# The first projection and the dilated attention of a decoder in one block, the row of maxima on ScalarE's queue

## The chip, the core and the metric

The kernel runs on one core of a Trainium2 chip. The metric is the device time of one execution in microseconds (us): 1810.17 us is the median of three runs before the change (1810.07 to 1810.32). The engines are TensorE (PE; PEld is its weight load), VectorE (DVE), ScalarE (ACT), GpSimd (POOL) and SyncE (SP); each works through its own instructions in order and waits on semaphores, and SP and ACT here also issue DMAs (SPq, ACTq).

## The reference

A two-layer decoder on 4 sequences of 512 tokens of width 256. The change lies in its first attention, which sees the tokens as 2 sequences of 1024, with 16 heads of 16 dimensions, and three branches of segment length `w` and dilation `r`: (128, 1), (256, 2), (512, 4).

```python
qkv = x @ c_attn_w + c_attn_b                 # then q, k, v through second weights
scores = einsum('bhsid,bhsjd->bhsij', qg, kg) # qg, kg: positions of one branch
scores = where(causal, scores, finfo.min)
p = exp(scores - m); s = p.sum(-1); o = einsum(p, vg) / s; lse = m + log(s)
...                                           # over the three branches:
wts = exp(L - L.max(0)); y = (wts * O).sum(0) / wts.sum(0)
x = layernorm(x + (y @ o_w + o_b))
```

With one maximum for each query and head over all branches, the three branches become one sum of exponentials: what has to be known before the first exponential is the row of these maxima.

## The kernel before

Tokens are worked in B = 4 batches of 512. `merged_weights` multiplies the two weight layers. Then come two blocks, each of which ends with a barrier of all engines.

`first_projection` (L419 to L505) makes q and k of every batch: `NM` = 4 products of 128 x 512 per batch, each from fp32 matmuls into its own bank (L448). ScalarE adds the bias and writes the fp16 high part (L463), VectorE the fp16 rest (L472), SP stores both to DRAM (`store`, L481), and `stacks.load` (L215) brings a batch back in another layout: 65 rows per head, four loads of 16 partitions each for q and for k, 2 MB in all. High and low parts have two buffers, so ScalarE's batch i waits for the stores of batch i - 2 (L460). Batch 0's values are made here too (L453, L476), stored and read back as `a_ve` (L401 to L417). SP's order: edges, store 0, load 0, store of values 0, store 1, load of values 0, load 1, store 2, store 3.

`dilated_attention` (L545 to L867) first finds batch 0's maxima in 28 units (`UNITS`; a unit is one of 7 column blocks of four heads): TensorE writes a masked score tile into one of two banks (L625, L629), VectorE reduces it (L813), and a bank is free again when it is reduced (L622). `first_branches`, `keep_first`, `last_branch` and `best` turn these into a row of 16 x 512 (`mt`), and SP sends it into the last partition of the q stack (L591). Every first score of a batch waits for that row (L652).

The main loop runs over steps s, 28 per batch. A step has on TensorE the scores of s (L656, L660), one or two maxima of the next batch (`max_units`, over the batch's first `MAX_STEPS` = 22 steps), and the weighted sum of step s - 3 (L673). On ScalarE it has the exponential (L789). Tables by step (`KEEP_AT`, `VALUES_AT` and so on) put the division, the output projection, the norm and the next batch's values (L724, L847) at fixed steps; the row is turned at steps 22 to 24. SP, after each row, stores and loads the next batch's values, and loads batch 3 and `ctxT` when a stack buffer is free. Of the three q stacks the second lies in the space of `ctxT`, so batch 1's row and loads read `ctxT` in the profile.

Of the kernel before, what the change touches and what calls it, by code (L numbers as in the profile page):

```python
# [418 lines left out]
def first_projection(nc, k, wq, wk, wv, bias, bv, q_dram, k_dram, stacks, values):  # L419

    NM = 2 * KD
    with Stage(nc) as ctx:
        hi = ctx.enter_context(nc.sbuf_tensor("a_hi", [P, 2, NM, SEQ], F16))
        lo = ctx.enter_context(nc.sbuf_tensor("a_lo", [P, 2, NM, SEQ], F16))
        ps = [ctx.enter_context(nc.psum_tensor(f"a_ps{j}", [P, SEQ], F32)) for j in range(NM)]
        pv = [ctx.enter_context(nc.psum_tensor(f"a_pv{j}", [P, SEQ], F32)) for j in range(TILES)]
        product_done = Signal(ctx, nc, "a_product_done", NM)
        hi_ready = Signal(ctx, nc, "a_hi_ready", NM)  # L430
        lo_ready = Signal(ctx, nc, "a_lo_ready", NM)
        v_done = ctx.semaphore("a_v_first_done")
        v_kept = ctx.semaphore("a_v_first_kept")
        ones_set = ctx.semaphore("a_ones_set")
        vx = values.wide
        stored = [Signal(ctx, nc, f"a_stored{n}", 16 * 2 * NM) for n in range(2)]
        block = ctx.enter_context(nc.Block())

        @block.tensor
        def _(pe):  # L440
            for i in range(B):
                cols = slice(i * SEQ, (i + 1) * SEQ)
                for j in range(NM):
                    w, m = (wq, j) if j < KD else (wk, j - KD)
                    if i >= 1:
                        pe.wait_ge(lo_ready.sem, lo_ready.at(i - 1, j + 1))
                    for c in range(KD):
                        last = pe.matmul(ps[j][:, :], w[:, c, m * P:(m + 1) * P], k["xT"][:, c, cols], start=(c == 0), stop=(c == KD - 1))  # L448
                    last.then_inc(product_done.sem, 1)
                for t in range(TILES if i == 0 else 0):  # L450
                    tok = slice(t * P, (t + 1) * P)
                    for c in range(KD):
                        last = pe.matmul(pv[t][:, 0:D], k["xT"][:, c, tok], wv[:, c, :], start=(c == 0), stop=(c == KD - 1))  # L453
                    last.then_inc(v_done, 1)

        @block.scalar
        def _(act):
            for i in range(B):
                if i >= 2:
                    act.wait_ge(stored[i % 2].sem, stored[i % 2].at(i // 2 - 1, 16 * 2 * NM))  # L460
                for j in range(NM):
                    act.wait_ge(product_done.sem, product_done.at(i, j + 1))
                    act.activation(hi[:, i % 2, j, :], ps[j][:, :], ACT.Identity, bias=bias[:, j:j + 1]).then_inc(hi_ready.sem, 1)  # L463

        @block.vector
        def _(dve):
            for t in range(TILES):
                dve.memset(vx[:, t, :, DH:2 * DH], 1.0).then_inc(ones_set, 1)
            for i in range(B):
                for j in range(NM):  # L470
                    dve.wait_ge(hi_ready.sem, hi_ready.at(i, j + 1))
                    dve.scalar_tensor_tensor(lo[:, i % 2, j, :], ps[j][:, :], bias[:, j:j + 1], hi[:, i % 2, j, :],  # L472
                                             ALU.add, ALU.subtract).then_inc(lo_ready.sem, 1)
                for t in range(TILES if i == 0 else 0):
                    dve.wait_ge(v_done, t + 1)
                    dve.tensor_tensor(vx[:, t, :, 0:DH], pv[t][:, 0:D].rearrange("p (h d) -> p h d", d=DH),  # L476
                                      bv[:, :].rearrange("p (h d) -> p h d", d=DH), ALU.add).then_inc(v_kept, 1)

        @block.sync
        def _(sp):  # L480
            def store(i):  # L481
                for j in range(NM):
                    dst = q_dram if j < KD else k_dram
                    rows = slice((j % KD) * P, (j % KD + 1) * P)
                    sp.wait_ge(hi_ready.sem, hi_ready.at(i, j + 1))
                    sp.dma_start(dst[0, rows, batch_cols(i)], hi[:, i % 2, j, :]).then_inc(stored[i % 2].sem, 16)
                    sp.wait_ge(lo_ready.sem, lo_ready.at(i, j + 1))
                    sp.dma_start(dst[1, rows, batch_cols(i)], lo[:, i % 2, j, :]).then_inc(stored[i % 2].sem, 16)

            for half in (0, 2, 1):  # L490
                stacks.set_edges(sp, k["edges"], half)
            store(0)
            sp.wait_ge(stored[0].sem, stored[0].at(0, 16 * 2 * NM))
            stacks.load(sp, 0)
            sp.wait_ge(ones_set, TILES)
            sp.wait_ge(v_kept, TILES)
            values.store(sp, 0)
            store(1)
            values.load(sp, 0)
            sp.wait_ge(stored[1].sem, stored[1].at(0, 16 * 2 * NM))  # L500
            stacks.load(sp, 1)
            store(2)
            store(3)
            for n in range(2):
                sp.wait_ge(stored[n].sem, stored[n].at(1, 16 * 2 * NM))  # L505

# [4 lines left out]
MAX_STEPS = 22  # L511
# [15 lines left out]
FIRST_BRANCHES_AT, KEEP_FIRST_AT, LAST_BRANCH_AT = MAX_STEPS, MAX_STEPS + 1, MAX_STEPS + 2  # L527
# [17 lines left out]
def dilated_attention(nc, k, w, stacks, values, wv, bv, wo, bo):  # L545


    with Stage(nc) as ctx:
# [8 lines left out]

        mx = sb("mx", [P, MAX_SLOTS, H], F16)
# [23 lines left out]
        v_done, v_kept = sig("v_done", 2), sig("v_kept", TILES)  # L582
        block = ctx.enter_context(nc.Block())

        @block.sync
        def _(sp):
            stacks.load(sp, 2)
            sp.dma_start(k["x"][:, :, :], w["x"]).then_inc(x_loaded, 16)
            for i in range(B):
                sp.wait_ge(m_best.sem, m_best.at(i, 2))  # L590
                sp.dma_start(stacks.q[i % 3][MAX_ROW:ROWS, :, :], mt[:, :]).then_inc(m_row[i % 2].sem, 16)  # L591
                if i == 1:
                    sp.wait_ge(t_done.sem, t_done.at(0, UNITS))
                    stacks.load(sp, 3)
                if i == 2:
                    sp.wait_ge(t_done.sem, t_done.at(1, UNITS))
                    sp.dma_start(k["ctxT"][:, :, :], w["ctxT"]).then_inc(ctx_loaded, 16)
                if i < B - 1:
                    sp.wait_ge(v_kept.sem, v_kept.at(i, TILES))
                    values.store(sp, i + 1)  # L600
                    if i >= 1:
                        sp.wait_ge(exp_read.sem, exp_read.at(i - 1, UNITS))
                    values.load(sp, i + 1)
            sp.wait_ge(ctx_loaded, 16)
# [11 lines left out]
        def _(pe):  # L616
            def maximum(i, u):
# [31 lines left out]
            def scores(s):  # L649
                i, g, j = s // UNITS, s % UNITS // BLOCKS, s % BLOCKS  # L650
                if s % UNITS == 0:
                    pe.wait_ge(m_row[i % 2].sem, m_row[i % 2].at(i // 2, 16))  # L652
# [30 lines left out]
            def turn_y(i, c):  # L683
                if c == 1:
                    pe.wait_ge(yT_kept.sem, yT_kept.at(i, 1))
                elif i >= 1:
                    pe.wait_ge(xT_ready.sem, xT_ready.at(i - 1, KD))
                if c == 0 and i < B - 1:
                    pe.wait_ge(v_kept.sem, v_kept.at(i, TILES))
                pe.wait_ge(y_kept.sem, y_kept.at(i, 2 * c + 2))  # L690
                for t in range(TILES):
                    last = pe.transpose(misc[:, t * P:(t + 1) * P], y[:, t, c * P:(c + 1) * P], k["ident"][:, :])
                last.then_inc(y_turned.sem, 1)
# [22 lines left out]
            def value(i, two):  # L716
                if two == 1:
                    pe.wait_ge(v_kept.sem, v_kept.at(i - 1, 2))
                elif i >= 2:
                    pe.wait_ge(xT_ready.sem, xT_ready.at(i - 2, KD))  # L720
# [6 lines left out]

            for half in range(3):
                stacks.wait_edges(pe, half)
            stacks.wait_loaded(pe, 0)  # L730
            pe.wait_ge(mx_set, 1)
            for u in range(UNITS):
                maximum(0, u)
            first_branches(0)
            last_branch(0)
            for s in range(LAST_STEP + 1):
# [14 lines left out]
                for i, two in each_task(VALUES_AT, s):  # L751
                    if i < B - 1:
                        value(i + 1, two)
# [9 lines left out]
        def _(act):  # L763
# [18 lines left out]

            keep_first(0)
            for s in range(LAST_STEP + 1):
# [15 lines left out]
                if i < B and u == KEEP_FIRST_AT:  # L800
                    keep_first(i)

        @block.vector
        def _(dve):
# [37 lines left out]
            def keep_values(i, two):  # L842
                if two == 0:
                    dve.wait_ge(values.stored[i - 1], 16)
                dve.wait_ge(v_done.sem, v_done.at(i - 1, two + 1))
# [3 lines left out]

# [1866 lines left out]
```

## Time and profile before

| | before |
|---|---|
| median of 3 runs, us | 1810.17 |
| the profiled execution, us | 1810.44 |
| its span, us | 1808.6 |
| TensorE busy over the span | 1447.9 us (80%) |
| VectorE busy | 876.9 us (48%) |
| ScalarE busy | 568.8 us (31%) |
| mean granted clock of TensorE | 0.864 |
| the two blocks, us from the span's start | 20 to 89, 89 to 368 |

Read: the span is the time from the first to the last instruction that the profile shows. A share of busy time is a mean over the whole decoder; the two blocks fill the first fifth of it. The granted clock is 1.0 at 2.4 GHz and 0.5 at 1.2 GHz.

### The profile page before, as it was taken

The page shows a single profiled execution, that of the slowest core. Times are in us where ns is not written, and L with a number is a line of the kernel's source. Part 1 is how long each engine was busy: PE and PEld are TensorE (multiplying, and loading weights), DVE is VectorE, ACT ScalarE, POOL GpSimd, SP SyncE. Part 2 cuts the span into 40 slices and gives each one's busy share as a digit, 9 for nine tenths or more (in the row PEclk, how much of TensorE's full clock was granted, in tenths as well). Part 3 has the DMA queues.
Part 4 walks back from the last instruction along what each step waited for, and adds up shares of the span by engine and source line. Part 5 has one row for each costly group of instructions (what it writes and reads, how often), then busy time and mean ns, then how long its engine had stood idle before and what let it go on. Part 6 is the DMA issues. An engine that isn't in the chain of part 4 may idle for free. (4 is left out here: it accounts for less than half of the span.)

```text
span 1808.6 us, 28472 instructions
## 1 busy us (share of the span) xinstructions
PE 1447.9 (80%) x9526; PEld 840.1 (46%) x9527; DVE 876.9 (48%) x2030; ACT 568.8 (31%) x1128; POOL 270.6 (15%) x236
## 2 busy tenths in 40 slices
PE   7188988769994059999983657998989969999997
PEld 4055655435553048787752442333424224444544
DVE  3064533224335634454459557675757143636353
ACT  2013333411113323333331311354545622212221
POOL 0020000000006723333127310000000010000000
PEclk9669888979995579999986766798989989999999
DMA  6953331020405734444233056204140040000000
GB/s 149 197 94 81 33 112 65 1 94 12 157 1 185 259 110 137 140 143 139 65 123 115 25 59 108 85 8 53 15 45 1 1 189 1 12 0 12 0 12 12
DMA packets 78545, 137.82 MB, mean 76 GB/s; under 512 B 9219, under 2 KB 57340, under 8 KB 77180
## 3 DMA queue, kind: packets, MB, share of 16 engines
q1 hardware_dynamic: 69628, 123.04, 26.9%
q0 software_dynamic: 3072, 8.39, 1.4%
q10 hardware_dynamic: 5760, 5.25, 0.8%
q8 instruction: 54, 0.88, 0.2%
q14 instruction: 31, 0.25, 0.1%
HBM read 94.06 MB, written 42.21 MB: 75 GB/s over the span
## 5 line engine op out<-in xcount | busy, mean ns | idle before, releaser
L2386 DVE CUSTOM_DVE_ANT_0 c_masked<-c_bank,c_masks 128x512 f32<-128x512 f32 x256 | 165.7, 690 | 75.2 <-PE c_bank L2262 74.4
L2362 ACT ACTIVATE c_probs<-c_score 128x512 f32<-128x512 f32 x256 | 145.5, 602 | 110.1 <-PE c_score L2291 103.2
L1575 PE MATMUL e_h<-e_xh,m_wh 128*128 128x128 f16 x640 | 128.8, 225 | 0.1
L1575 PE MATMUL e_h<-e_xl,m_wh 128*128 128x128 f16 x640 | 126.3, 221 | 0.0
L1575 PE MATMUL e_h<-e_xh,m_wl 128*128 128x128 f16 x640 | 126.1, 221 | 0.0
L813 DVE TENSOR_REDUCE a_mx<-a_max 128x4 f16<-128x512 f32 (+2 forms) x192 | 81.1, 465 | 91.2 <-PE a_max L629 90.7
L2262 PE MATMUL c_bank<-c_ks,c_qs 65*128 65x512 f16 x256 | 112.8, 446 | 7.5 <-PEq L47 5.6
L1627 ACT ACTIVATE e_hf<-e_h,e_b_in 128x128 f32<-128x128 f32 x320 | 91.5, 369 | 74.5 <-PE e_h L1575 74.3
L2579 DVE CAST f_high<-f_hf 128x512 bf16<-128x512 f32 x96 | 44.4, 463 | 144.7 <-ACT f_hf L2560 143.7
L789 ACT ACTIVATE a_probs<-a_score 128x512 f32<-128x512 f32 x112 | 66.9, 597 | 141.8 <-PE a_score L660 141.8
L2290 PE MATMUL c_score<-c_masks,ident 128*128 128x512 f16 x256 | 100.6, 393 | 12.0 <-DMA c_ks<-k_parts 11.4
L1586 PE MATMUL e_y<-m_wh,e_hh 128*128 x320 | 90.3, 282 | 19.9 <-issue 15.3
L2501 PE MATMUL f_bank<-f_high,f_wh 128*128 128x512 bf16 x256 | 97.1, 379 | 5.6 <-DVE f_low L2581 5.6
L2291 PE MATMUL c_score<-c_qs,c_ks 66*128 66x512 f16 x256 | 100.0, 391 | 0.0
L2560 ACT ACTIVATE f_hf<-f_bank,f_scale 128x512 f32<-128x512 f32 x64 | 44.0, 688 | 174.1 <-PE f_bank L2501 174.1
L2501 PE MATMUL f_bank<-f_low,f_wh 128*128 128x512 bf16 x256 | 97.0, 379 | 0.0
L2501 PE MATMUL f_bank<-f_high,f_wh_late 128*128 128x512 bf16 x256 | 97.0, 379 | 0.0
L2501 PE MATMUL f_bank<-f_low,f_wh_late 128*128 128x512 bf16 x256 | 97.0, 379 | 0.0
L1586 PE MATMUL e_y<-m_wh,e_hl 128*128 x320 | 90.0, 281 | 0.0
L1586 PE MATMUL e_y<-m_wl,e_hh 128*128 x320 | 90.0, 281 | 0.0
L1680 DVE CAST e_hh<-e_hf 128x512 f16<-128x512 f32 x80 | 36.3, 454 | 103.1 <-ACT e_hf L1627 103.0
L625 PE MATMUL a_max<-causal,ident 128*128 128x512 f16 x112 | 52.8, 471 | 38.9 <-DVE a_mx L850 38.5
(368 smaller groups left out, 2948.3 us busy)
## 6 DMA issues: line engine op xcount, KB each, us to landing
g_raw<-in_moe_w SPq DMA_DIRECT2D x32, 512.0 KB, 4.4
e_raw<-in_ffn_w SPq DMA_DIRECT2D x32, 352.0 KB, 3.4
ffn_high<-e_raw_high SPq DMA_DIRECT2D x32, 176.0 KB, 1.9
ffn_low<-e_raw_low SPq DMA_DIRECT2D x32, 176.0 KB, 2.0
f_wl<-ffn_low SPq DMA_DIRECT2D x1, 5632.0 KB, 23.1
x_slots<-x_zeros SPq DMA_DIRECT2D x1, 5120.0 KB, 16.4
e_xt<-x_slots SPq DMA_DIRECT2D x40, 128.0 KB, 2.0
y_slots<-e_y ACTq DMA_DIRECT2D x40, 128.0 KB
```

Source lines behind the costliest of these rows:

```text
L625: pe.matmul(bank[:, :], k["ident16"][:, :], k["causal"][:, :], start=True, stop=False, skip_group_check=True)
L789: act.activation(probs[:, s % PROBS, :, :].rearrange("p m c -> p (m c)"), score[s % SCORE_BANKS][:, :], ACT.Exp).then_inc(exp_done.sem, 1)
L813: last = dve.tensor_reduce(mx[:, max_slot(j, h), h:4 * g + 4:step], s[:, first::step, :], AX.X, ALU.max)
L1575: last = pe.matmul(hb[half * GROUPS + g][:, n * P:(n + 1) * P], weights(ws, base + (c * HID + hc * P), P), xs[:, half, c * P:(c + 1) * P], ...
L1586: last = pe.matmul(yb[half][:, 0:D], hs[:, half, hc * P:(hc + 1) * P], weights(ws, base + (W_IN + hc * D), D), start=(hc == 0 and hs is hh ...
L1627: last = act.activation(hf[:, half, hc * P:(hc + 1) * P], hb[half * GROUPS + g][:, n * P:(n + 1) * P], ACT.Gelu, bias=b_in[:, bass.ds(e_at ...
L2262: pe.matmul(banks[u % MAX_BANKS][:, :], stacks.q[half][0:MAX_ROW, h, t * P:(t + 1) * P], stacks.kk[half][0:MAX_ROW, h, :], start=True, sto ...
L2290: pe.matmul(out, k["ident16"][:, :], mask_k[:, kt, :], start=True, stop=False)
L2291: last = pe.matmul(out, stacks.kk[half][0:ROWS, h, kt * P:(kt + 1) * P], stacks.q[half][0:ROWS, h, :], start=False, stop=True)
L2362: act.activation(probs[:, n % 2, h, :], score[p % SCORE_BANKS][:, :], ACT.Exp).then_inc(exp_done.sem, 1)
L2386: dve.tensor_tensor_reduce(masked[:, u % 2, :], banks[u % MAX_BANKS][:, :], mask_q[:, t, :], 1.0, MASKED, ALU.add, ALU.max, mx[:, t, h:h + ...
L2501: last = pe.matmul(out, stationary, moving, start=first and n == 0, stop=last_one and n == len(pairs) - 1)
```

## The change

The two functions become one block, `dilated_attention`; the barrier between them goes.

- High and low parts live in the tile `x` until x itself is loaded, which SP now does after batch 0's row is found. Products use three score banks and one `u` bank; values use `misc`.
- TensorE projects batches 0 to 2, with batch 0's values between. Batch 3's four projections and batch 1's values stand among the first maxima, one ahead of every four units; VectorE's low parts and value additions stand at the same places.
- Values are made two batches ahead instead of one (`value(i + 2)` in batch i).
- SP's order: store 0, load 0, store 1, load 1, store of values 0, store 2, load of values 0, store 3, store of values 1, then behind batch 0's row x, values 1 and load 2.
- ScalarE issues the row (`send_row`) itself, for later batches at step 24; `MAX_STEPS` falls from 22 to 20, and with it the steps of the row's turns.

```diff
-MAX_STEPS = 22
+MAX_STEPS = 20
...
+FIRST_BRANCHES_AT, KEEP_FIRST_AT, LAST_BRANCH_AT, SEND_ROW_AT = MAX_STEPS, MAX_STEPS + 1, MAX_STEPS + 2, MAX_STEPS + 4
+QK_TILES = 2 * KD
+MAXIMA_EACH = 4
...
+        parts = k["x"][:, :, :].bitcast(F16)
+        hi, lo = parts[:, 0:2 * QK_TILES, :], parts[:, 2 * QK_TILES:4 * QK_TILES, :]
...
+        product = score + u_bank[0:1]
...
+            store(0)
+            wait_stored(0)
+            stacks.load(sp, 0)
+            store(1)
+            wait_stored(1)
+            stacks.load(sp, 1)
...
+            values.store(sp, 0)
+            store(2)
+            values.load(sp, 0)
+            store(3)
...
+            values.store(sp, 1)
+            sp.wait_ge(m_best.sem, m_best.at(0, 2))
+            sp.dma_start(k["x"][:, :, :], w["x"]).then_inc(x_loaded, 16)
+            values.load(sp, 1)
             stacks.load(sp, 2)
...
+            for b in range(1, B):
+                sp.wait_ge(m_best.sem, m_best.at(b, 2))
+                if b + 1 < B:
+                    sp.wait_ge(v_kept.sem, v_kept.at(b + 1, TILES))
+                    values.store(sp, b + 1)
+                sp.wait_ge(t_done.sem, t_done.at(b - 1, UNITS))
...
@@ PE
+            for i in range(B - 1):
+                for j in range(QK_TILES):
+                    project_in(i, j)
+                if i < 2:
+                    value(0, i)
...
             for u in range(UNITS):
+                if u % MAXIMA_EACH == 0:
+                    turn = u // MAXIMA_EACH
+                    if turn < QK_TILES:
+                        project_in(B - 1, turn)
+                    elif turn < QK_TILES + 2:
+                        value(1, turn - QK_TILES)
+                if u == 0:
+                    stacks.wait_loaded(pe, 0)
                 maximum(0, u)
...
@@ ACT
+            def send_row(i):
+                act.wait_ge(m_best.sem, m_best.at(i, 2))
+                act.dma_start(stacks.q[i % 3][MAX_ROW:ROWS, :, :], mt[:, :]).then_inc(m_row[i % 2].sem, 16)
+
+            for i in range(B):
+                if i >= 2:
+                    act.wait_ge(stored[i % 2].sem, stored[i % 2].at(i // 2, 0))
+                for j in range(QK_TILES):
+                    act.wait_ge(product_done.sem, product_done.at(i, j + 1))
+                    act.activation(hi[:, i % 2 * QK_TILES + j, :], product[j][:, :], ACT.Identity,
+                                   bias=bias[:, j:j + 1]).then_inc(hi_ready.sem, 1)
             keep_first(0)
+            send_row(0)
...
@@ DVE
             for u in range(UNITS):
+                if u % MAXIMA_EACH == 0:
+                    turn = u // MAXIMA_EACH
+                    if turn < QK_TILES:
+                        low(B - 1, turn)
+                    elif turn < QK_TILES + 2:
+                        keep_values(1, turn - QK_TILES)
                 maximum(0, u)
...
-                    if i < B - 1:
-                        keep_values(i + 1, two)
+                    if i + 2 < B:
+                        keep_values(i + 2, two)
```

## Rows read from the trace of the kernel before

**Rows 1.** windows by stage: busy us (count) per engine, granted clock, DMA share, GB/s

```profile
20.00:62.00 42.00, 31.16 (x80) 15.12 (x80) 13.63 (x24) 11.96 (x17) 0.00 (x0) 0.91 0.82 156
62.00:89.00 27.00, 0.00 (x0) 0.00 (x0) 0.72 (x2) 0.00 (x0) 0.00 (x0) 0.50 1.06 182
89.00:123.00 34.00, 28.54 (x153) 15.57 (x154) 22.23 (x51) 0.57 (x1) 7.05 (x4) 0.50 0.75 125
123.00:168.00 45.00, 44.10 (x484) 28.53 (x485) 23.35 (x58) 17.15 (x30) 2.19 (x1) 0.96 0.07 25
```

**Rows 2.** waits of PE, 89 to 360 us: releaser, us, times, longest

```profile
PE a_max L625 <- DVE a_mx L850: 38.5, 1, 38.5
PE a_score L656 <- DMA a_qs<-a_mt: 12.6, 3, 5.2
PE a_score L656 <- DMA ctxT<-a_mt: 6.7, 1, 6.7
```

**Rows 3.** timeline, first block: start, us, engine, line, operation [idle <-releaser]

```profile
20.11 3.67 PE L448 MATMUL a_ps<-xT,wq 128*128 128x512 f32 x8 [1.21 <-PEq L47]
...
22.11 0.69 ACT L463 ACTIVATE a_hi<-a_ps,qk_bias 128x512 f16<-128x512 f32 x1 [0.75 <-PE a_ps L448]
...
22.83 0.75 DVE L472 SCALAR_TENSOR_TENSOR a_lo<-a_ps,qk_bias,a_hi 128x512 f16<-128x512 f32 x1 [1.54 <-ACT a_hi L463]
...
33.24 0.59 SPq L220 DMA_DIRECT2D a_qs<-q_parts  x1
...
38.50 0.52 SPq L401 DMA_DIRECT2D v_wide<-a_v_wide  x1
...
59.27 2.42 ACT L463 ACTIVATE a_hi<-a_ps,qk_bias 128x512 f16<-128x512 f32 x4 [14.14 <-DMA k_parts<-a_lo]
```

**Rows 4.** 2 us windows around TensorE's last projections (columns as rows 1)

```profile
50.00:52.00 2.00, 1.27 (x3) 0.20 (x2) 0.00 (x0) 0.00 (x0) 0.00 (x0) 1.00 1.15 112
52.00:54.00 2.00, 0.00 (x0) 0.00 (x0) 0.00 (x0) 0.00 (x0) 0.00 (x0) 1.00 1.01 298
54.00:56.00 2.00, 0.00 (x0) 0.00 (x0) 0.00 (x0) 0.00 (x0) 0.00 (x0) 0.70 1.06 391
```

**Rows 5.** timeline, end of the first maxima to the first score

```profile
115.05 1.76 DVE L813 TENSOR_REDUCE a_mx<-a_max 128x1 f16<-128x128 f32 x8 [0.27 <-PE a_max L629]
...
120.81 0.53 SPq L591 DMA_DIRECT2D a_qs<-a_mt  x1
...
122.94 0.61 PE L656 MATMUL a_score<-causal_t,ident 128*128 128x512 f16 x1 [2.94 <-DMA a_qs<-a_mt]
```

**Rows 6.** timeline, unit costs in the loop and its first change of batch

```profile
126.57 0.69 DVE L813 TENSOR_REDUCE a_mx<-a_max 128x4 f16<-128x512 f32 x1 [1.01 <-PE a_max L629]
...
152.70 1.89 PE L724 MATMUL a_misc<-wv,xT 128*128 128x256 f32 x8
...
167.82 0.68 DVE L823 TENSOR_TENSOR a_mt<-a_max,a_mrow 16x512 f16<-16x512 f32 x1
...
173.82 0.54 SPq L591 DMA_DIRECT2D ctxT<-a_mt  x1
...
177.90 0.61 PE L656 MATMUL a_score<-causal_t,ident 128*128 128x512 f16 x1 [6.73 <-DMA ctxT<-a_mt]
...
191.53 0.38 PE L656 MATMUL a_score<-causal_t,ident 128*128 128x512 f16 x1
...
192.88 0.39 PE L656 MATMUL a_score<-causal_t,ident 128*128 128x512 f16 x1
```

**Rows 7.** timeline, the second and third change of batch

```profile
242.80 0.61 PE L656 MATMUL a_score<-causal_t,ident 128*128 128x512 f16 x1 [5.20 <-DMA a_qs<-a_mt]
...
306.94 0.61 PE L656 MATMUL a_score<-causal_t,ident 128*128 128x512 f16 x1 [4.48 <-DMA a_qs<-a_mt]
...
319.03 0.38 PE L656 MATMUL a_score<-causal_t,ident 128*128 128x512 f16 x1
```

**Rows 8.** the tile y_slots: DMA issues on ACT's queue, ns min/median/max

```profile
L1633 ACTq DMA_DIRECT2D y_slots<-e_y x40: 338/338/961, 669.3 to 930.8; - x40
```

More of the change, by code:

```diff
@@ L417, in load @@
             sp.dma_start(ve[:, 6, heads, :], src).then_inc(done, 16)
[L419 to L505, printed above, removed]
@@ L586, in _, with store @@
         def _(sp):
-            stacks.load(sp, 2)
[L588 to L593, printed above, removed]
+            def store(i):
+                for j in range(QK_TILES):
+                    dst, n = (q_dram if j < KD else k_dram), i % 2 * QK_TILES + j
+                    rows = slice((j % KD) * P, (j % KD + 1) * P)
+                    sp.wait_ge(hi_ready.sem, hi_ready.at(i, j + 1))
+                    sp.dma_start(dst[0, rows, batch_cols(i)], hi[:, n, :]).then_inc(stored[i % 2].sem, 16)
+                    sp.wait_ge(lo_ready.sem, lo_ready.at(i, j + 1))
+                    sp.dma_start(dst[1, rows, batch_cols(i)], lo[:, n, :]).then_inc(stored[i % 2].sem, 16)
@@ new lines, in wait_stored @@
+            def wait_stored(i):
+                sp.wait_ge(stored[i % 2].sem, stored[i % 2].at(i // 2 + 1, 0))
+            for half in (0, 1, 2):
+                stacks.set_edges(sp, k["edges"], half)
+            store(0)
[4 more added lines that the diff above has]
+            stacks.load(sp, 1)
+            sp.wait_ge(ones_set, TILES)
+            sp.wait_ge(v_kept.sem, v_kept.at(0, TILES))
+            values.store(sp, 0)
@@ L616, in _, with project_in @@
         def _(pe):
+            def project_in(i, j):
+                w, m = (wq, j) if j < KD else (wk, j - KD)
+                if i >= 1:
+                    pe.wait_ge(lo_ready.sem, lo_ready.at(i - 1, j + 1))
+                for c in range(KD):
+                    last = pe.matmul(product[j][:, :], w[:, c, m * P:(m + 1) * P], k["xT"][:, c, i * SEQ:(i + 1) * SEQ],
+                                     start=(c == 0), stop=(c == KD - 1), skip_group_check=True)
+                last.then_inc(product_done.sem, 1)
             def maximum(i, u):
@@ L751, in _ @@
                 for i, two in each_task(VALUES_AT, s):
-                    if i < B - 1:
-                        value(i + 1, two)
+                    if i + 2 < B:
+                        value(i + 2, two)
                 for i, kk in each_task(TURN_X_AT, s):
@@ L801, in _ @@
                     keep_first(i)
+                if i < B and u == SEND_ROW_AT:
+                    send_row(i)
         @block.vector
```

59 lines of the change are left out of this document (39 added, 20 removed).

## The prediction

> **What bounds the kernel now.** I read the stretches first, then the waits, then the instructions in order of time. The change touches only the first 368 us of the 1808.6 us span, so what counts is which wait ends last there. In [rows 1] TensorE has no matmul at all from 62 to 89 us while the DMA engines are full, then works from 89 to 123 us at a granted clock of 0.50 (the 1.2 GHz level); later the loop over batches keeps it 98% busy (44.10 of 45 us) at 0.96. [Rows 2] name the rest: one wait of 38.5 us ahead of the first maximum, then four of the scores for the row of maxima, 12.6 us in three and 6.7 us in one; the first of the four, 2.94 us at 122.94, opens the loop [rows 5]. So the stretch up to 89 us is bound by transfers in SP's queue, the next by TensorE and VectorE in turn at the low clock, and the loop by TensorE, with a hole at each change of batch. VectorE, ScalarE and GpSimd have room in all three.
>
> **Why the first hole is there.** In the old first block batch 3's products reach ScalarE only when the stores of batch 1 have landed: that is the activation at 59.27 with 14.14 us idle, released by a k_parts store [rows 3]. SP's queue ahead of it is: loads of batch 0 from 33.24, the store of values at 38.50, the stores of batch 1. The loads move 2 MB at about 112 GB/s until about 52.3 us (eight windows from 36 to 52, the last of them in [rows 4]); then the queue reaches 391 GB/s [rows 4]. After 59 us SP still loads batch 1 and stores batches 2 and 3, and the block's end waits for the last store; TensorE has been done with all projections but the last four since about 51 us.
>
> **Term 1, the first maxima.** The new block needs for them only batch 0's loads (landed about 52.5) and, on VectorE, the low half of batch 3's first product, which stands ahead of the first reduction in VectorE's order and needs batch 1's stores landed. The store of values (1 MB, 2.7 to 2.9 us at the rate above) has gone behind the loads of batch 1, so that landing moves from 59.27 to 56.4. Activation 0.69 and low half 0.75 [rows 3] give a first reduction at 57.9, which also frees the first bank. TensorE has meanwhile made two maxima and stood from about 54 us, so it starts low: after its old stop at 51.3 the clock read 1.00, then 0.70 [rows 4], then 0.50 [rows 1].
>
> Per turn of four maxima TensorE now has a projection first. Eight matmuls take 3.67 us [rows 3], one projection is four, so 1.8 us at full clock and 3.6 at half. A step of score, maximum and weighted sum is 1.35 us at full clock (191.53 to 192.88) [rows 6], so a maximum is 0.45, or 0.9 at half. A reduction is 0.69 [rows 6]. One turn at full clock: projection 1.8, activation 0.69, low half 0.75, two reductions 1.4 before the bank of the fourth maximum is free, that maximum 0.45, hand-overs 0.4: 5.5 us. At half: projection 3.6, 0.69, 0.75, one reduction 0.7, two maxima 1.8, hand-overs 0.2: 7.7. A turn with two tiles of values has 1.89 us of matmuls [rows 6] and one VectorE addition pair of about 0.75 instead: 4.9 or 7.1. The last turn has neither: VectorE's two left-over reductions and four slow ones (1.76 us for two units [rows 5]) make 5.4.
> Turn 0 ends on TensorE at 57.9 + 0.7 + 1.8 = 60.4. I take turn 1 at 7.1 (clock rising on the way), turns 2 and 3 at 5.5, 4 and 5 at 4.9, the rest 5.4: 60.4 + 7.1 + 11.0 + 9.8 + 5.4 = 93.7. All at full clock from turn 1 it is 92, all at half 60.4 + 23.1 + 14.2 + 5.4 = 103. I take the upper clock because the projections are long unbroken work, as in the old block, which ran at 1.00 up to their end [rows 4]; the rows nearest to the other end are the old maxima, which stayed at 0.50 to their end [rows 1]. The old ones ended at 115.05 + 1.76 = 116.8 [rows 5]. Gain 23.1 us, bounds 13.8 and 25.
> From there to the first score the path is old: turns, row, landing, 122.94 - 116.8 = 6.1 us [rows 5]. The row's own 2.13 us from issue to first score (120.81 to 122.94) can become 4.08 where x (2 MB), now issued at the same moment from SP, shares the engines; 4.08 is the row of batch 1, which landed behind loads of values [rows 6]. The old row shared nothing. Price 0 to 2, taken 1; the ScalarE issue is bounded by 0.34 us, the shortest issue on its queue [rows 8], and nothing behind it is due. **Term 1: 23.1 - 1 = 22 us.**
> Covers: values of batch 0 go out after batch 1's loads (57 to 75 us), land near 79, are loaded by about 88, and are due three scores after 100. If they were late each us would count. The same landing at 79 releases VectorE's second addition of values, due about 80. x lands near 107, and what was added to it is due at step 37 of the loop, 37 x 1.35 = 50 us in. The loads of batch 1 (18 us from 56.4) and of batch 2 (behind x and values, about 129) are due at 100 and 148.
>
> **Term 2, the row at a change of batch.** At the first one the maxima row was ready at 167.82 + 0.68 = 168.5, but SP was waiting for and issuing the transfer of values and issued the row only at 173.82; TensorE stood 6.73 us to 177.90 [rows 6]. At the next two it stood 5.20 and 4.48 [rows 7]: 16.4 us together. With 20 steps instead of 22 the row is ready two steps (about 2 us) earlier, near the end of step 23, and ScalarE issues it behind step 24's exponential and copy, about 2.8 us ahead of the first score that needs it (steps 25 to 27 at 0.9 to 1.3 us). Landing 2.13 to 4.08 as above: 0 to 1.3 us stand, taken 0.7 each. What else waits is small: ScalarE's wait finds the row ready, and the next exponential is late by the issue, 0.34 to 0.55 us, covered by three banks of scores. SP's store of values now starts beside the row, which is the upper bound's case. Saved 16.4 - 2.1 = 14.3, bounds 12.5 and 16.4.
> Behind the long holes TensorE ran at 1.2 GHz: from 177.90 to 191.53, 13.6 us for five steps, six maxima and one set of turns [rows 6]; at the full clock five steps of 1.35, one more maximum of 0.45 and turns of 0.5 take 7.7. The second change repeats it (13.6 us), the third runs 306.94 to 319.03 [rows 7] for seven steps without maxima, about 7.3 at full clock. Saved 5.9 + 5.9 + 4.8 = 16.6, if the hole stays short; in the two us after TensorE's old stop the clock still read 1.00 [rows 4].
> The Trainium skill, DMA: Bandwidth & Descriptors, "Issuing engines are not separate DMA queues", says that DMAs of all issuers interleave on the same 16 engines, and a second issuer saves only sequencer time. The 5.3 us between row ready and row issued are just such time, so the trace agrees; were its saving "usually small" here too, the second rival below would hold.
>
> **Term 3, values moved.** Batch 1's values leave the loop, so one batch of three loses two calls, 1.89 us each [rows 6], in a loop bound by TensorE: 3.7 us saved; their cost in the maxima's turns is in term 1. The two fewer steps move maxima, not their number: taken 0, bounds 0.5 lost and gained. The removed barrier is inside term 1. One more: the loop's own start. It came up from 0.50 within about 3.4 us at 122.94, but at the other starts in 12 to 13.6 us; a slow rise at the new first score costs up to 5, taken 0.
>
> **Sum.** 22 + 14.3 + 16.6 + 3.7 = 56.6, say 57. The profiled execution took 1810.44 us, 0.27 above the median of 1810.17, so 1753.8 on the profile and 1753 us against the median.
>
> **Rivals.** (a) The low clock stays through the maxima, and the loop starts slowly: 9.3 us lost in term 1, 5 in the start, 1 us more on the first row: 1768. For it: the old maxima never rose. Against: dense projections between them. 25%. (b) The row gains nothing by its own queue, because it lands late beside the store of values: holes of 4 us and the low clock behind them come back, 31 us lost: 1784. For it: the 4.08 us landing beside transfers. Against: 2.13 alone, and that store is 1 MB, 2.8 us. 8%. (c) Slower: TensorE falls low at the new first score and the denser steps (1.4 maxima each) never lift it. A step at half clock takes 2.4 us (13.6 less turns 0.9 and a maximum 0.9, over five) against 1.35, 0.44 us lost in each us, so from 130 us of such a loop on the 57 are gone. Three batches and the last, whose steps take 1.5 for 0.9 [rows 7], would cost 28 x 1.05 x 3 + 28 x 0.6 = 105 us: 1858. Against it: every start in the trace rose within 13.6 us. 3%. (d) The change doesn't do what it says: the reductions wait behind a landing much later than 56.4, the maxima overlap no transfer. If they began at 75 us, behind batch 1's loads, 18 us are lost: 1771. 6%.
>
> **How the numbers follow.** The forecast has 55%, 1747 to 1760: its best end is 25 + 16.4 + 16.6 + 3.7 + 0.8, about 63 us. What lies beyond has 3%. Case (a) reaches 1771 with its rows at their late bound and takes in (d). The range is 1746 to 1772; outside stay (b), (c) and odds. Some 0.2%, 3.6 us, is about what a measurement of this kernel can tell from no change. Faster 0.95, same 0.01, slower 0.04.
>
> **What would show it.** Batch 3's first activation near 56 us; the first reduction near 58; the last of the first maxima between 92 and 103 us, with the granted clock there deciding; the first score near 100; the waits of scores for the row under 1.5 us at three batch changes and the clock near 1.0 across them; batch 2 the shortest of the three. It is wrong if values or x come late, if a hole of several us remains, or if the low clock spreads over the loop.

## The result, and the profile after

The changed kernel takes 1756.84 us (median of 4 executions, 1753.87 to 1766.97) against 1810.24 for the kernel before: a ratio of 0.9712, 95% interval 0.9673 to 0.9752. The profiled execution took 1753.87 us, its span is 1752.1 at a mean granted clock of 0.887. The forecast was 1753 us, a gain of 57; by the medians the gain is 53.4.

Windows by stage, changed kernel (columns as in [rows 1]); the first two answer to [rows 1]:

```profile
19.00:57.00 38.00, 30.65 (x84) 15.18 (x85) 13.91 (x25) 10.14 (x14) 0.00 (x0) 0.86 0.77 124
57.00:89.00 32.00, 24.58 (x157) 14.64 (x156) 21.29 (x53) 2.06 (x3) 0.00 (x0) 0.96 1.04 212
89.00:100.00 11.00, 1.97 (x14) 0.94 (x12) 1.36 (x2) 0.57 (x1) 0.00 (x0) 0.56 0.88 315
100.00:145.00 45.00, 41.07 (x424) 26.68 (x423) 22.52 (x56) 13.49 (x23) 9.30 (x4) 0.92 0.54 82
```

The 27 us without a matmul are gone: from 57 to 89 us TensorE does the first maxima at 0.96 while the DMA engines are as full as before (share 1.04 for 1.06). But a new gap stands from 89 to 100 us (1.97 us of work), and the loop behind it is not full either (41.07 of 45 us). The waits of PE, 20 to 320 us, answer to [rows 2] and name both:

```profile
PE a_score L618 <- DMA a_qs<-a_mt: 9.6, 2, 8.4
PE a_max L585 <- DVE a_mx L803: 9.6, 10, 2.7
PE a_misc L675 <- ACT x L376: 7.4, 2, 6.0
PE a_max L585 <- DMA a_ks<-k_parts: 4.7, 1, 4.7
PE a_max L589 <- issue: 3.1, 1, 3.1
```

The 38.5 us ahead of the first maximum are 4.7 (the loads of batch 0) plus 9.6 in ten pieces beside VectorE. Four waits of scores (19.3 us) are two: 8.4 at the first score, 1.2 at the second change. "issue" means that TensorE waited for nothing that the profile shows. The timeline at those places (the first four lines answer to [rows 3, 5], the last two to [rows 7]):

```profile
53.59 0.69 ACT L768 ACTIVATE x<-a_score,qk_bias 128x512 f16<-128x512 f32 x1 [8.03 <-DMA k_parts<-x]
55.05 1.28 DVE L803 TENSOR_REDUCE a_mx<-a_max 128x4 f16<-128x512 f32 x2
57.47 3.04 PE L573 MATMUL a_score<-xT,wq 128*128 128x512 f32 x4
87.08 1.68 DVE L803 TENSOR_REDUCE a_mx<-a_max 128x1 f16<-128x128 f32 x8 [0.17 <-PE a_max L589]
92.07 0.34 SPq L539 DMA_DIRECT2D x<-in_x  x1
92.07 0.62 ACTq L761 DMA_DIRECT2D a_qs<-a_mt  x1
99.62 0.58 PE L618 MATMUL a_score<-causal_t,ident 128*128 128x512 f16 x1 [8.36 <-DMA a_qs<-a_mt]
119.82 0.38 PE L589 MATMUL a_max<-a_ks,ctxT 65*128 65x128 f16 x4 [3.08 <-issue]
205.21 0.51 ACTq L761 DMA_DIRECT2D a_qs<-a_mt  x1
210.16 0.39 PE L618 MATMUL a_score<-causal_t,ident 128*128 128x512 f16 x1 [1.23 <-DMA a_qs<-a_mt]
```

The first row of maxima (16 KB) leaves ScalarE's queue in the same moment as x (2 MB) leaves SyncE's, and TensorE can start only 7.55 us later; before it was 2.13 [rows 5]. The DMA issues of 85 to 135 us (KB each, us to landing) say the same of the transfers themselves:

```profile
x<-in_x SPq DMA_DIRECT2D x1, 2048.0 KB, 8.6
...
a_qs<-a_mt ACTq DMA_DIRECT2D x1, 16.0 KB, 7.4
```

The first scores of the four batches and the start of the next stage (GpSimd's clearing of x_zeros) place the gain. All runs below are in this table, with these five starts of the profiled execution in us; the time is the median, the ratio that to the kernel before on the same chip, in the same group of runs. Three executions far outside the rest (2472 us of the kernel before, 4756 of the changed kernel again, 3528 of load 2 late) are left out of the ratios and move these medians by less than 0.2 us.

| kernel | score 0 | batch 1 | batch 2 | batch 3 | next stage | time us | ratio (95%) |
|---|---|---|---|---|---|---|---|
| before | 122.94 | 177.90 | 242.80 | 306.94 | 367.85 | 1810.24 | 1 |
| changed | 99.62 | 152.97 | 210.16 | 259.76 | 317.24 | 1756.84 | 0.9712 (0.9673 to 0.9752) |
| changed, again | 101.30 | 154.82 | 212.96 | 262.56 | 318.54 | 1759.34 | 0.9706 (0.9671 to 0.9741) |
| x behind the first row | 99.12 | 153.38 | 209.85 | 265.55 | 321.53 | 1750.72 | 0.9650 (0.9613 to 0.9686) |
| rows by SyncE | 95.75 | 148.22 | 202.54 | 252.14 | 308.10 | 1747.92 | 0.9655 (0.9620 to 0.9691) |
| load 2 late | 101.57 | 150.79 | 207.19 | 259.54 | 316.91 | 1753.57 | 0.9676 (0.9640 to 0.9712) |
| before, row by ScalarE | 122.80 | 175.73 | 239.41 | 299.74 | 361.29 | 1803.02 | 0.9961 (0.9948 to 0.9975) |
| 22 steps | 100.52 | 154.17 | 217.87 | 271.00 | 328.60 | 1769.50 | 0.9778 (0.9761 to 0.9795) |
| no interleaving | 94.83 | 141.28 | 197.10 | 254.31 | 310.29 | 1750.04 | 0.9659 (0.9640 to 0.9678) |
| first row by SyncE | 96.25 | 150.31 | 206.64 | 256.24 | 312.20 | 1752.15 | 0.9670 (0.9645 to 0.9694) |
| rows by SyncE, 22 steps | 96.13 | 146.50 | 200.19 | 249.60 | 305.57 | 1745.62 | 0.9647 (0.9630 to 0.9665) |
| values behind the maxima | 94.78 | 141.23 | 197.01 | 254.18 | 311.67 | 1747.49 | 0.9648 (0.9629 to 0.9667) |
| both edits | 92.66 | 139.08 | 193.39 | 242.99 | 298.95 | 1738.31 | 0.9606 (0.9589 to 0.9622) |
| both edits, 18 steps | 92.14 | 137.71 | 191.28 | 240.53 | 297.97 | 1737.88 | 0.9603 (0.9586 to 0.9621) |

Of the 56.6 us between the two profiled executions (1810.44 and 1753.87) the first score gives 23.3 (some 1.1 of them because the whole block starts earlier, at 18.93), the four batches 27.3, and the rest of the span 5.9. That rest, from the next stage's start to the end, is 1440.75 us before and 1434.86 after; over all runs here it lies between 1434.6 and 1441.5 whatever was edited, so the 5.9 are scatter and not the change's.

### The profile page after: what moved, and what is told of

It is laid out like the page before. It is cut to its first block and busy times, and to the rows that moved or that the text cites. A ratio compares the mean times of both kernels' runs of the same rounds, so it can differ in the third digit from the quotient of the medians.

```text
span 1752.1 us, 28452 instructions
## 1 busy us (share of the span) xinstructions
PE 1427.0 (81%) x9526; PEld 828.9 (47%) x9527; DVE 875.4 (50%) x2030; ACT 568.6 (32%) x1128; POOL 269.0 (15%) x236
## 3 DMA queue, kind: packets, MB, share of 16 engines
q0 software_dynamic: 3072, 8.39, 1.4%
## 5 line engine op out<-in xcount | busy, mean ns | idle before, releaser
L2299 PE MATMUL c_score<-c_masks,ident 128*128 128x512 f16 x256 | 100.7, 393 | 11.4 <-DMA c_ks<-k_parts 10.8
L2311 PE MATMUL c_u<-c_probs,c_ve 128*32 128x512 f32 x512 | 72.4, 640 | 2.7 <-ACT xT L161 2.7
```

Source lines behind the costliest of these rows:

```text
L2299: pe.matmul(out, k["ident16"][:, :], mask_k[:, kt, :], start=True, stop=False)
L2311: last = pe.matmul(u_bank[32 * m:32 * m + 32, :], ve[:, kt, 4 * g + m, :], probs[:, kt % 2, m, :], start=(kt == 0), stop=(kt == TILES - 1) ...
```

## Experiments

The theory after the result: the first row is late because it shares the DMA engines with x; the holes at the changes of batch closed because nothing stands ahead of the row any more; the stall at 116.7 comes with the loads of batch 2's stack. The rivals stand in each expectation. The first four ran on one chip, with the changed kernel among them as their base.

**The changed kernel again.**

> The changed kernel as it is, for its spread and as the base for the other runs of this chip. If the stall of TensorE inside one maximum of batch 0 (3.1 us at 116.7, releaser 'issue') comes from the loads of the stack of batch 2 that are under way then, it stands here again, at the same instruction within a few us, and the median is near 1756 with a spread above 3 us. If that stall was an accident of one execution, it is gone and the profiled time is 3 to 6 us lower.

The stall stood again, 3.12 us at 121.68 on the same line, L589, and so did the wait for the first row (8.39 us). All but one of its executions lay between 1757.1 and 1760.6 us. Both losses belong to the program, not to one execution. The wait for the row at the second change varies between executions: it is 2.11 us here and was 1.23 in the first profile, with the clock at 1.00 behind it in both. The lines of this run:

```profile
121.68 0.38 PE L589 MATMUL a_max<-a_ks,ctxT 65*128 65x128 f16 x4 [3.12 <-issue]
...
212.96 0.39 PE L618 MATMUL a_score<-causal_t,ident 128*128 128x512 f16 x1 [2.11 <-DMA a_qs<-a_mt]
```

**x behind the first row.**

```diff
             sp.wait_ge(m_best.sem, m_best.at(0, 2))
+            sp.wait_ge(m_row[0].sem, m_row[0].at(0, 16))
             sp.dma_start(k["x"][:, :, :], w["x"]).then_inc(x_loaded, 16)
```

> SyncE waits for the first row of maxima to land before it sends x (2 MB), the values of batch 1 and the stack of batch 2. Theory (the row is late because its 16 descriptors share the DMA engines with x): the row lands in 2.1 to 2.5 us instead of 7.4, the first score comes near 94.5 instead of 99.6, TensorE's clock stays above 0.50 for part of 90 to 104 us, and the whole is 5 to 8 us faster than the changed kernel: about 1749. Rival (ScalarE's queue itself is slow to start this DMA): the row still takes about 7 us, the first score stays near 99.6, and the whole is the same or up to 2 us slower because x and values come later.

The row's line of the DMA issues in this run:

```profile
a_qs<-a_mt ACTq DMA_DIRECT2D x1, 16.0 KB, 2.2
```

2.2 us from the same queue of the same engine, so it was x (and the loads of values behind it), not ScalarE's queue, that cost 5.2 us. The median fell by 8.6 us. The first score came at 99.12 and not near 94.5, and the clock still read 0.50 from 94 to 104 us, so a row that lands early does not lift the clock by itself. The profiled execution was the slowest of the five (1758.85): the first maximum started at 53.57 instead of 51.20, as the loads of batch 0 landed later, the row left at 96.82 instead of 92.07, and behind a wait of 2.08 us at the second change the clock read 0.50 from 214 to 222 us.

**Rows by SyncE.** SyncE sends each row straight behind its wait for it, ahead of x and of the store of values; ScalarE sends none.

```diff
             sp.wait_ge(m_best.sem, m_best.at(0, 2))
+            send_row(sp, 0)
             sp.dma_start(k["x"][:, :, :], w["x"]).then_inc(x_loaded, 16)
...
                 sp.wait_ge(m_best.sem, m_best.at(b, 2))
+                send_row(sp, b)
                 if b + 1 < B:
```

> All four rows of maxima are issued by SyncE, straight behind its wait for them and ahead of x and of the store of values; the rest is the changed kernel. Theory (own queue is what closed the holes at the changes of batch; my term 2 by its first name): holes of 4 to 6 us and a clock of 0.50 behind them come back, about 25 us lost, some 1775 to 1785. Rival (what closed them is that nothing stands ahead of the row any more: the transfer of values that SyncE issued first in the old loop is gone from in front of it, and two steps fewer): waits at the changes stay under 1.5 us, the first row lands in about 2.1 us ahead of x, first score near 94.5, and the whole is 4 to 8 us faster than the changed kernel, about 1750.

The rival held, and by more than it said: 11.4 us faster than the changed kernel, no execution of the one within the range of the other (1747.3 to 1752.2). The timeline of the second change:

```profile
197.40 0.68 DVE L811 TENSOR_TENSOR a_mt<-a_max,a_mrow 16x512 f16<-16x512 f32 x1 [0.67 <-PE a_max L602]
198.10 0.54 SPq L521 DMA_DIRECT2D a_qs<-a_mt  x1
...
198.68 0.58 SPq L401 DMA_DIRECT2D v_wide<-a_v_wide  x1
...
202.54 0.39 PE L623 MATMUL a_score<-causal_t,ident 128*128 128x512 f16 x1
```

The row is issued 0.02 us after it is ready, 0.58 us ahead of the store of 1 MB, and the score waits for nothing. The same queue with the right order does better than a queue of its own. x, 0.60 us behind the first row, does not hold it up either: 2.1 us. The first score still waits 3.05 us for it, and the clock reads 0.50 from 95 to 101 us.

**Load 2 late.**

```diff
             values.load(sp, 1)
+            sp.wait_ge(t_done.sem, t_done.at(0, 14))
             stacks.load(sp, 2)
```

> SyncE waits for the 14th score of batch 0 before it issues the loads of batch 2's stack. Theory (TensorE's stall of 3.1 us at 116.7 is a fetch of its own instructions that stands behind these loads): the loads fall near 118 to 140 us, the stall is gone from 116.7 and comes back, if at all, at the first fetch inside the new window; batch 0 is up to 4 us shorter if no fetch falls there, about 1752. Rival (the stall belongs to that instruction or to the low clock of the loop's start): it stays at the same maximum of batch 0, and the time is the same.

Windows of 116 to 120 us, the changed kernel first, then this one:

```profile
116.00:120.00 4.00, 0.92 (x10) 0.52 (x10) 0.51 (x1) 1.07 (x2) 0.00 (x0) 1.00 1.12 124
```

```profile
116.00:120.00 4.00, 4.00 (x55) 2.41 (x54) 2.37 (x4) 2.03 (x4) 0.00 (x0) 1.00 0.02 4
```

With the loads moved to 124 us and later no stall of over 1.2 us is left; batch 0 is 49.2 us instead of 53.5, the median 5.8 us lower. The loads cause the stall, directly or by what they delay. That it is TensorE's fetch of instructions is argued only: the trace has one "instruction" packet of 16 KB between 116 and 120 us, but it also has one inside the moved loads, and there TensorE lost nothing that stands out. In the kernel without interleaving, further down, one lands between 112 and 116 us beside the same loads, and TensorE is busy throughout (5.00 of 5 us from 110 to 115 and from 115 to 120). So such a packet beside the loads is not enough for a stall, and the cause stays open. The Trainium skill, Runtime: NRT & Kernel Launch, "Instruction fetch mechanics", says that each engine fetches its program in such blocks by DMA and that crossing one is mostly hidden; if the stall is one, it was not hidden beside full DMA engines.

**The kernel before with the row by ScalarE, and the changed kernel with 22 steps.** They part the own queue from the two fewer steps; ScalarE's SEND_ROW_AT is four steps behind the last maximum in both.

```diff
             for i in range(B):
-                sp.wait_ge(m_best.sem, m_best.at(i, 2))
-                sp.dma_start(stacks.q[i % 3][MAX_ROW:ROWS, :, :], mt[:, :]).then_inc(m_row[i % 2].sem, 16)
...
+                if i < B and u == SEND_ROW_AT:
+                    send_row(i)
```

> The kernel before with one thing changed: the four rows of maxima are issued by ScalarE (four steps after the last maximum) instead of SyncE; 22 steps stay. Theory (what held the row was SyncE's wait for and issue of the transfer of values ahead of it): the first change issues the row near 169 instead of 173.8 us, TensorE waits 0.5 to 2 us at each change instead of 6.7, 5.2 and 4.5, the clock stays near 1.0 where the wait is under 2 us, and the whole takes 1778 to 1790, some 20 to 32 us less than the kernel before; the first score stays near 123. Rival (without the two fewer steps, or beside the store of values, the row lands late all the same): waits of 4 us or more remain with the low clock behind them, 1800 to 1810.

```diff
-MAX_STEPS = 20
+MAX_STEPS = 22
```

> The changed kernel with the maxima of the next batch spread over 22 steps instead of 20, so the row is sent two steps later. Theory (two steps fewer are needed beside the own queue): waits of 1.5 to 4 us for the row at all three changes and the low clock behind them, 10 to 20 us lost against the changed kernel, 1767 to 1777. Rival (the row has time to spare even at 22): waits at the changes under 1.5 us and the same time as the changed kernel, 1755 to 1760.

The own queue alone gave 0.9961, some 7 us of the 20 to 32 expected. Timeline of the first change in the kernel before with the row by ScalarE:

```profile
169.91 0.37 SPq L408 DMA_DIRECT2D a_ve<-v_wide  x1
170.25 0.53 ACTq L783 DMA_DIRECT2D ctxT<-a_mt  x1
170.32 2.45 SPq L413 DMA_DIRECT2D a_ve<-v_wide  x4
...
175.73 0.61 PE L654 MATMUL a_score<-causal_t,ident 128*128 128x512 f16 x1 [4.02 <-DMA ctxT<-a_mt]
```

The row leaves 3.6 us earlier than before (173.82 [rows 6]), in the middle of the load of values, and takes 5.4 us to land. Waits of 4.02, 3.98 and 3.15 us remain, with the clock at 0.50 behind them. With 22 steps the changed kernel lost about 12 us, as the theory had it, though the third wait is shorter than it said: waits of 1.83, 2.65 and 0.67, and behind the first of them, in 4 us windows:

```profile
154.00:158.00 4.00, 3.83 (x26) 2.15 (x27) 0.69 (x1) 0.95 (x2) 0.00 (x0) 0.50 1.14 132
158.00:162.00 4.00, 4.00 (x34) 2.01 (x32) 1.38 (x2) 0.84 (x2) 0.00 (x0) 0.50 1.13 116
162.00:166.00 4.00, 4.00 (x29) 2.32 (x28) 1.38 (x2) 1.35 (x3) 0.00 (x0) 0.50 1.13 117
166.00:170.00 4.00, 4.00 (x31) 2.61 (x33) 0.78 (x2) 0.91 (x2) 0.00 (x0) 0.50 1.13 120
170.00:174.00 4.00, 4.00 (x45) 2.52 (x39) 2.22 (x5) 1.37 (x3) 0.00 (x0) 0.92 1.06 243
```

A wait of 1.83 us was followed by some 16 us at the lower level, where TensorE was busy all the time.

**Rows by SyncE with 22 steps**, the same edit of the steps on the kernel with SyncE's order.

> All rows by SyncE as before in the changed kernel, with 22 steps instead of 20. Theory (SyncE's order saves at the changes only what the row lost beside the store, some 2 us of landing; the two steps are a second, separate margin): waits of 0.5 to 2.5 us at the changes, with the low clock behind one or two of them, 1752 to 1764. Rival (the order of SyncE's queue is all that counts): the same as with 20 steps, 1747 to 1750.

The theory fell: no wait for a row at any change, and 0.9647 against 0.9655 with 20 steps. The two steps are worth about 12 us where ScalarE sends the row beside a store, and nothing where SyncE sends it ahead.

**The first row alone by SyncE.**

```diff
             sp.wait_ge(m_best.sem, m_best.at(0, 2))
+            sp.dma_start(stacks.q[0][MAX_ROW:ROWS, :, :], mt[:, :]).then_inc(m_row[0].sem, 16)
             sp.dma_start(k["x"][:, :, :], w["x"]).then_inc(x_loaded, 16)
...
-            send_row(0)
```

> The changed kernel with the first row alone issued by SyncE, straight ahead of x; the other three rows stay with ScalarE. Theory (a row beside a large transfer of another queue lands late, wherever it is): first score near 95.7 as with all rows by SyncE, but 1 to 2 us of wait for the row at the second change, beside the store of values, and in some runs a low clock behind it: 1749 to 1755, 1 to 6 us slower than with all rows by SyncE (1747.9). Rival (only the first row suffered): 1747 to 1749.

First score at 96.25, a wait of 1.97 us at the second change, 1752.15 us: as the theory had it, though its five executions (1744.5 to 1756.3) reach down to the rival's, and its interval overlaps that of all rows by SyncE.

**No interleaving.** Batch 3's projections ahead of all first maxima; batch 1's values behind them, while the row lands.

```diff
+            for turn in range(QK_TILES):
+                project_in(B - 1, turn)
             for u in range(UNITS):
...
                 maximum(0, u)
             first_branches(0)
             last_branch(0)
+            for two in range(2):
+                value(1, two)
```

> The changed kernel with batch 3's four projections all ahead of the first maxima, and the values of batch 1 behind them, instead of one of each per four maxima. Theory (the projections between the maxima hide VectorE's reductions and keep the clock up): the maxima start near 67 us, run at the low clock in turn with VectorE as in the kernel before (28 us), end near 95 and the first score comes near 102 to 106 us; 3 to 7 us slower than the changed kernel, 1760 to 1765. Rival (all that counted was that the first maxima no longer stand behind the old block's transfers): the maxima end near 89 and the time is within 2 us of the changed kernel.

Neither held: faster than the changed kernel. Windows, the changed kernel first, then this one:

```profile
57.00:88.00 31.00, 24.39 (x153) 14.45 (x151) 20.53 (x50) 2.06 (x3) 0.00 (x0) 0.96 1.08 219
88.00:94.00 6.00, 1.78 (x12) 1.00 (x12) 2.11 (x6) 0.57 (x1) 0.00 (x0) 0.70 0.72 218
94.00:104.00 10.00, 4.38 (x26) 3.01 (x27) 1.38 (x2) 1.19 (x2) 3.22 (x2) 0.50 0.96 365
```

```profile
57.00:88.00 31.00, 27.89 (x145) 15.62 (x146) 22.52 (x52) 0.57 (x1) 0.00 (x0) 0.50 1.10 216
88.00:94.00 6.00, 5.08 (x12) 3.54 (x12) 0.76 (x2) 0.00 (x0) 0.00 (x0) 0.50 0.09 30
94.00:104.00 10.00, 10.00 (x115) 6.55 (x113) 6.26 (x11) 4.18 (x7) 0.00 (x0) 0.96 0.75 270
```

The back-to-back maxima run at 0.50 throughout, and still the row is sent at 87.54 instead of 92.07. It also lands alone, in 2.2 us, as SyncE sends x only behind these values. The matmuls for values fill the wait for it (two calls, 3.78 and 3.65 us), and the loop starts at 0.96 instead of 0.50: batch 0 takes 46.5 us instead of 53.4 (3.1 of the difference are the stall of the changed kernel, which is absent here). What it has left is the second change, a wait of 1.46 us with the clock at 0.50 behind it (batch 2 takes 57.2 us).

**Values behind the maxima**, with the projections between them as in the changed kernel.

> The changed kernel with one projection of batch 3 per four maxima as it is, and only the two tiles of values of batch 1 moved behind the maxima, into the wait for the first row; the rows stay with ScalarE, and SyncE sends x behind these values, so the first row lands with nothing beside it. Theory (what made the loop start well without interleaving is TensorE's work while the row lands, not the place of the projections): first score near 92 to 95, granted clock above 0.9 within 2 us of it, batch 0 in 46 to 49 us, 1747 to 1752. Rival (the back-to-back maxima made the difference): clock 0.50 at the first score for 4 us or more and 1755 to 1760.

As the theory had it: 94.78, a clock of 1.00 from 94 to 104 us, 46.5 us for batch 0. So the place of the projections makes no difference that these runs can tell (0.9648 against 0.9659), and the work beside the landing row is what counts. The row is sent here at 89.54: of the 4.5 us by which it left earlier without interleaving, some 2.5 come with moving the values alone.

The two kernels also show the same maxima at either level of the clock, with no projection between them; the kernel without interleaving first:

```profile
72.00:77.00 5.00, 5.00 (x28) 2.54 (x27) 4.00 (x11) 0.00 (x0) 0.00 (x0) 0.50 1.08 269
```

```profile
75.00:80.00 5.00, 4.09 (x35) 2.23 (x35) 4.77 (x14) 0.00 (x0) 0.00 (x0) 1.00 1.04 356
```

Two maxima take 1.89 us at 0.50 (72.98 to 74.87), where TensorE is busy all the time, and 1.47 at 1.00 (75.22 to 76.69), where VectorE sets the pace. Twice the clock takes off a fifth, since VectorE's reductions bound the pair from below.

**Both edits together**: values behind the maxima and no interleaving, rows by SyncE.

> Both single edits that gained, together: batch 3's projections all ahead of the first maxima and batch 1's values behind them, while the row lands; and all rows by SyncE, ahead of x and of the store of values. Theory (each takes away a different loss: the values fill the wait for the first row, so that the loop starts at the full clock; SyncE's order keeps the later rows ahead of the stores): first score near 94.8, clock 1.00 from there, no wait above 0.7 us at the changes, the block ends near 301 and the whole takes 1738 to 1743. Rival (the two gains are the same one, or the later x and load of batch 2's stack bring a new wait): 1746 to 1752.

The theory held: 1738.31 us, 0.9606 (0.9589 to 0.9622), below the changed kernel's interval. Against rows by SyncE alone, where the first row lands in the same 2.1 us, the first score is 3.1 us earlier and batch 0 takes 46.4 us instead of 52.5 (1.2 of that is a stall with no releaser). So the work beside the landing row gains apart from how fast the row lands. Windows at its four first scores, all at the full clock:

```profile
92.00:94.00 2.00, 2.00 (x20) 1.46 (x19) 1.02 (x3) 0.60 (x1) 0.00 (x0) 1.00 0.62 238
139.00:141.00 2.00, 2.00 (x32) 1.24 (x25) 0.69 (x1) 1.02 (x2) 0.00 (x0) 1.00 0.42 111
193.00:195.00 2.00, 2.00 (x29) 1.11 (x29) 0.51 (x1) 1.19 (x2) 0.00 (x0) 1.00 0.75 190
243.00:245.00 2.00, 2.00 (x31) 1.06 (x28) 0.00 (x0) 1.39 (x3) 0.00 (x0) 1.00 0.00 0
```

The same with 18 steps:

> As the first of this call, with the maxima of the next batch spread over 18 steps instead of 20. Theory (with SyncE's order nothing is late at 20 any more): the same time within 2 us. Rival (the rows still land just in time, and two more steps of room save the rest of the waits or the low clock behind them): 2 to 5 us faster. Denser steps that starve ScalarE's exponentials would make it 2 us or more slower.

1737.88 us: the same, as the theory had it.

## Why the prediction came out, and where it didn't

**The sum agreed partly by offset.** 56.6 us were forecast and 56.6 lie between the profiled executions, but made up otherwise: 23.3 for 22 at the first score, 27.3 for 34.6 in the batches (holes 14.3, clock 16.6, values 3.7), and 5.9 of scatter elsewhere. That the total came out to a few tenths of a us is luck: the batches gave 7.3 us less than forecast, and the first score and the scatter made up for it. By the medians the gain is 53.4.

**The first hole** was read rightly. Batch 3's first activation came at 53.59 (56.4 forecast), the first reduction at 55.05 (57.9), 1.1 us of that from the earlier start.

**The turns of maxima** were forecast somewhat too slow: they took 6.25, 5.15 and 5.15 us for 7.1, 5.5 and 5.5, though the first with values took 5.4 for 4.9. The last reduction ended at 88.76 instead of 93.7, 4.9 us early. The upper clock came as taken (1.00 from 60 us on), but it was worth less than the forecast made of it. Back to back, without projections and values between, all maxima ran at 0.50 and the row was still sent 4.5 us earlier; some 2.5 of these came with the values moved alone, the rest with the projections. By the two maxima that took 1.89 us at 0.50 and 1.47 at 1.00, the lower level costs 28 maxima about 6 us (an estimate); yet with the values behind, both orders reach the first score together (94.83 and 94.78). What the interleaved order would have taken at 0.50 no run shows, so the price of rival (a) stays open.

**The row beside x** is the term that missed: 0 to 2 us, taken 1, was 7.4 instead of 2.1, so 5.3. The bound came from a row that landed in 4.08 us behind the tail of a load of values; x (2 MB) starts together with the row. The experiment with x behind the row shows that the delay goes with x; that its length makes the difference to 4.08 us is argued.

**The start price** of the loop was taken at 0 with 5 as its bound. The clock stood at 0.50 from the landing wait to about 104 us, and the stall of 3.1 us at 116.7 with a clock of 0.64 in the four us behind it was in no term. Batch 0 gained 1.6 us where the hole of 6.73 at its end was to go. By batch, terms 2 and 3 make 6.0, 10.4, 13.4 and 4.8 us; the batches gained 1.6, 7.7, 14.5 and 3.4. Part of what batches 1 and 3 lack is a short stretch at the lower level that no term had: 0.50 from 197 to 199 us behind a wait of 0.86 us, and from 282 to 284 behind one of 1.39.

```profile
196.37 3.59 PE L688 MATMUL a_misc<-wv,xT 128*128 128x256 f32 x8 [0.86 <-DVE a_v_wide L837]
...
281.26 0.87 PE L675 MATMUL a_misc<-ident,x 128*128 128x128 f32 x4 [1.39 <-ACT x L376]
```

**The holes at the changes** closed as forecast: 0, 1.23 and 0 us with the clock at 1.00 across, the waits under 1.5 us in this profile (the second change waited 2.11 us in the other one); batch 2 was the shortest of the full loops (49.6). But the remedy was named wrongly. The step rightly saw SyncE's transfer of values between row ready and row issued; it took ScalarE's queue as what ends that. In the kernel before this queue alone gave some 7 us, and in the changed kernel it costs about 10 (11.4 by the medians, 9 by the ratios), most of it at the first row: with that row alone by SyncE the ratio is 0.9670, with all four 0.9655. What freed the row, by the code and the kernel with rows by SyncE, is that values are now projected one batch earlier, so that their store can stand behind the row (this was not tried on the kernel before, whose values are due too soon for that order). The two steps fewer make up for the row's slow landing beside the store; with SyncE's order 20 and 22 steps are equal within the noise, and so are 18 and 20 in the kernel with both edits. The sentence taken from the Trainium skill, DMA: Bandwidth & Descriptors, "Issuing engines are not separate DMA queues", spoke against the own queue and was right: DMAs of all issuers share the 16 engines, and here the second issuer lost (7.4 us for 2.1) what it saved at the sequencer. Rival (b), for which it spoke, put 31 us on rows that land late beside the store; they did land late there (3.6 and 4.9 us), but early enough with 20 steps, and with 22 some 12 us came back.

## What to carry to other kernels

In these runs a small transfer that an engine waits for was best placed ahead of the large ones on their own queue; a queue of its own put it beside them, not before them. When a handshake costs several us, look for matmuls that are due anyway and put them there: they fill the wait and keep the clock up for what follows, which was worth at least as much here as the wait itself (between rows by SyncE and both edits, 3.1 us at the first score and, without the stall, 4.9 in the batch behind it). Before work is interleaved to keep the clock up, look how much of the pace the clock sets in that stretch: here a fifth, as VectorE was close behind.

## What the runs showed of the hardware

16 KB on ScalarE's queue took 7.4 us beside 2 MB on SyncE's, 4.6 to 5.4 us amid a load of values, 3.6 to 5.8 us issued 0.8 us behind a store of 1 MB at 20 steps, and 2.1 to 2.2 us alone. On SyncE's own queue they took 2.1 us when issued 0.6 us ahead of the same 2 MB, and 2.1 to 3.3 us ahead of the store.

Waits of TensorE of 1.2 to 2.1 us at a change of batch left the granted clock at 1.00 behind them in three profiled executions and dropped it to 0.50 for some 6 us or more in five others. A wait of 1.39 us in the last batch left it at 1.00 in the kernel before (333 to 335 us) and was followed by 0.50 in the changed one (282 to 284 us). What decides is left open.

TensorE stood for 1.2 to 3.1 us, released by nothing in the profile, in six kernels while batch 2's stack was loading, at different instructions; in the kernels with the values behind the maxima it did not, though the same loads ran.
